# The four fp32 transposes of an attention step, placed singly between the score products

### What is the reference?

```python
def _gat_layer(x, W, adj):
    proj = x @ W
    Wh, Ws = jnp.split(proj, 2, axis=-1)
    scores = Wh @ Ws.T
    a = jax.nn.softmax(scores, axis=-1) * adj
    out = a @ Wh
    out = out + x
    return jax.nn.leaky_relu(out, NEG_SLOPE)
```

### What does the change do?

The helper `turn` is split, so that one transpose can be issued alone. `make_scores` takes the chunk to be transposed and puts one transpose behind each of its first four products; the last two products follow one another. The wait for the mask stands ahead of the first product. A step without score products transposes as it did.

```diff
+            def turn_block(par, c, src, j):
+                b = c % 2
+                return pe.transpose(TURN_BANKS[b][:, j * P:(j + 1) * P],
+                                    src[:, par, c * CW + j * P:c * CW + (j + 1) * P], ident[:])
+
             def turn(par, c, src):
-                b = c % 2
                 for j in range(TPC):
-                    ins = pe.transpose(TURN_BANKS[b][:, j * P:(j + 1) * P],
-                                       src[:, par, c * CW + j * P:c * CW + (j + 1) * P], ident[:])
+                    ins = turn_block(par, c, src, j)
                 ins.then_inc(turned, 1)
...
-                def make_scores(t, par, c, t2, wait=True):
+                def make_scores(t, par, c, t2, wait=True, between=None):
...
+                    block = 0
                     for half in range(DH):
-                        ins = three_passes(pe, SCORE_BANKS[c % 4][:, :],
-                                           (wht[:, par, 0, half, :], wht[:, par, 1, half, :]),
-                                           (ws_hi[:, half, key], ws_lo[:, half, key]),
-                                           half == 0, half == DH - 1)
-                    ins.then_inc(scores_made, 1)
+                        for part, moving in ((0, ws_hi), (0, ws_lo), (1, ws_hi)):
+                            ins = pe.matmul(SCORE_BANKS[c % 4][:, :], wht[:, par, part, half, :],
+                                            moving[:, half, key], start=half == 0 and part == 0 and moving is ws_hi,
+                                            stop=half == DH - 1 and part == 1)
+                            if half == DH - 1 and part == 1:
+                                ins.then_inc(scores_made, 1)
+                            elif between is not None and block < TPC:
+                                turned_block = turn_block(*between, S, block)
+                                block += 1
+                                if block == TPC:
+                                    turned_block.then_inc(turned, 1)
...
                     for c in range(CHUNKS):
-                        if more >= 1 and c < last_step_c:
-                            make_scores(t + 1, 1 - par, c + LEAD, t2 + par)
-                        if more == 2 and c >= last_step_c:
-                            make_scores(t + 2, par, c - last_step_c, t2 + 1)
+                        between = None
                         if c < CHUNKS - 1:
                             pe.wait_ge(masked, n + c + 2)
-                            turn(par, c + 1, S)
+                            between = par, c + 1
                         elif more:
                             pe.wait_ge(masked, n + CHUNKS + 1)
-                            turn(1 - par, 0, S)
+                            between = 1 - par, 0
+                        if more >= 1 and c < last_step_c:
+                            make_scores(t + 1, 1 - par, c + LEAD, t2 + par, between=between)
+                        elif more == 2:
+                            make_scores(t + 2, par, c - last_step_c, t2 + 1, between=between)
+                        elif between is not None:
+                            turn(*between, S)
                         multiply(n + c, par, c, g)
```

### What does the profiler show before the change?

The page is one execution under the profiler, slowest core; times in us unless marked ns, Lnnn a source line. Parts: engine busy times, 40 slices in busy tenths (PEclk is TensorE's granted clock), DMA queues, the critical chain, the costliest instruction groups (busy, mean ns, idle before and its releaser), DMA issues.

```text
span 2171.8 us, 39253 instructions
## 1 busy us (share of the span) xinstructions
PE 2098.9 (97%) x12160; PEld 1772.9 (82%) x12160; DVE 1262.3 (58%) x2683; ACT 1057.8 (49%) x2163; POOL 734.0 (34%) x556
## 2 busy tenths in 40 slices
PE   3999999999999999989999999999999997999999
PEld 2788888888888888868888888888888886777777
DVE  5666666666666666656666666666666665222122
ACT  3644444444444444555444444454544546544443
POOL 6044444444444444402444444444444442000000
PEclk9999999999999999999999999999999998999999
DMA  6844444444444444355444444444444445233332
GB/s 203 242 123 135 126 132 129 126 140 139 131 139 132 143 132 139 121 150 173 132 143 133 139 131 135 126 137 128 129 132 126 134 134 167 67 129 128 125 117 92
DMA packets 176278, 295.38 MB, mean 136 GB/s; under 512 B 13936, under 2 KB 101232, under 8 KB 176240
## 3 DMA queue, kind: packets, MB, share of 16 engines
q1 hardware_dynamic: 151280, 269.79, 40.4%
q10 hardware_dynamic: 24096, 22.03, 3.0%
q0 software_dynamic: 864, 3.15, 0.4%
HBM read 219.41 MB, written 75.50 MB: 136 GB/s over the span
## 4 chain that ended last, share of the span: by engine, by line
PE 93%; DVE 2%; DMA 2%; issue 1%; ACT 1%; SPq 1%; ACTq 0%; DVEq 0%
PE bank L1003 21%; PE bank L225 12%; PE bank L223 12%; PE bank L224 12%; PE bank L1176 11%; PE bank L1007 11%; PE bank L986 10%; PE bank L1163 3%; DMA hch<-h_dram 2%; SPq L292 1%; DVE stats L748 0%; PE bank L1020 0%; PE bank L1131 0%; PE bank L1038 0%; DMA x_all<-in_x_dram 0%
## 5 line engine op out<-in xcount | busy, mean ns | idle before, releaser
L452 POOL TENSOR_TENSOR S<-S,adj_ring 128x512 f32<-128x512 f32 x512 | 696.8, 1361 | 1055.2 <-ACT S L543 1055.2
L1003 PE MATMUL bank<-wh,pt 128*128 128x512 f32 x2048 | 744.2, 395 | 0.0
L488 ACT CAST pt<-bank 128x512 fp32r<-128x512 f32 x512 | 300.2, 586 | 818.0 <-PE bank L986 817.7
L1007 PE MATMUL bank<-wh,pt 128*128 128x256 f32 x2048 | 599.8, 298 | 3.7 <-DVE pt L763 3.5
L813 DVE TENSOR_SCALAR_CACHE_REDUCE S<-bank 128x512 f32<-128x512 f32 x512 | 351.6, 688 | 388.4 <-PE bank L225 386.1
L763 DVE TENSOR_TENSOR pt<-bank,pt 128x512 fp32r<-128x512 f32 x512 | 352.7, 689 | 148.5 <-ACT pt L488 148.5
L1003 PEld LDWEIGHTS bank<-wh,pt 128*128 128x128 f32 x2048 | 385.5, 188 | 63.7
L225 PE MATMUL bank<-ws_hi,wht 128*128 128x512 f32 x1024 | 399.9, 390 | 0.0
L224 PE MATMUL bank<-ws_lo,wht 128*128 128x512 f32 x1024 | 398.4, 389 | 0.0
L223 PE MATMUL bank<-ws_hi,wht 128*128 128x512 f32 x1024 | 398.1, 389 | 0.0
L1007 PEld LDWEIGHTS bank<-wh,pt 128*128 128x128 f32 x2048 | 386.9, 189 | 7.8 <-DVE pt L763 5.3
(11 more groups left out here) (93 smaller groups left out, 1381.2 us busy)
## 6 DMA issues: line engine op xcount, KB each, us to landing
adj_ring<-in_adj_dram SPq DMA_DIRECT2D x256, 512.0 KB, 4.1
adj_bf_dram<-adj_bf SPq DMA_DIRECT2D x128, 256.0 KB, 3.5
adj_bf_tile<-adj_bf_dram SPq DMA_DIRECT2D x32, 1024.0 KB, 5.3
wht<-wht_dram SPq DMA_DIRECT2D x64, 256.0 KB, 3.3
hch<-h_dram SPq DMA_DIRECT2D x16, 512.0 KB, 4.5
wht_dram<-wt_hi SPq DMA_DIRECT2D x32, 256.0 KB, 2.7
wht_dram<-wt_lo SPq DMA_DIRECT2D x32, 256.0 KB, 3.6
h_res<-h_dram SPq DMA_DIRECT2D x64, 128.0 KB, 3.2
```

Of the source, the lines that this page charges most:

```text
L452: pool.tensor_tensor(s, s, adj_ring[:, q, part * CW:(part + 1) * CW], ALU.mult).then_inc(masked, 1)
L488: act.copy(pt_hi[:, par, :], TURN_BANKS[par][:, :]).then_inc(pt_hi_ready, 1)
L1003: ins = pe.matmul(ACC_BANKS[par][:, :], pt_hi[:, b, col], wh[:, k, :, :].rearrange("p a d -> p (a d)"), start=k == 0, stop=k == TILES - 1)
L1007: ins = pe.matmul(ACC_BANKS[par][:, 0:D], pt_lo[:, b, col], wh_hi[:, k, :], start=False, stop=False)
```

### What were the times without the change?

| what | value |
|---|---|
| time, median of 3 (lowest to highest) | 2173.56 us (2172.73 to 2176.22) |
| span of the profiled execution | 2171.8 us |
| TensorE matmuls busy, share of the span | 2098.9 us, 97% |
| TensorE weight loads busy | 1772.9 us, 82% |
| VectorE, ScalarE, GpSimd busy | 58%, 49%, 34% |
| TensorE busy between 500 and 900 us, within the loop | 400.00 of 400.00 us |
| granted clock of TensorE there | 1.00 |
| TensorE's share of the chain that ended last | 93% |

### What was expected?

TensorE, never idle in the loop, was taken as the bound. Per step 4 x 0.116 replaces 3 x 0.110 + 0.116, 0.018 us more, about 9 us over 496 steps; less a part for rounding, 2179 us, range 2171 to 2189.

### Did it help?

New time over old: 1.0115, so slower.

| | time, median us | span of the profiled execution, us |
|---|---|---|
| before | 2174.81 (2172.73 to 2176.22) | 2171.8 |
| changed | 2199.22 (2198.14 to 2202.24) | 2197.1 |

The ratio is 1.0115 with a 95% interval of 1.0101 to 1.0129: slower by 1.15%, 24.4 us, outside the range of 2171 to 2189 us.

A forecast was written before the change was run, and what follows sets the result against it.

The forecast's parts named there:

- TensorE sets the time, without idling: Attention loop: TensorE busy 400.00 of 400.00 us, so only distances between starts on TensorE count; a step lasts 3.19 us.
- a single transpose between products costs a little more than one in a group: Score products: 0.116 us ahead of a product against 0.110 ahead of a transpose; 0.018 us more a step, about 9 us.
- the load sets what a transpose costs: Transposes on TensorE: each waits for the next weight load, which starts only once the matmul before has started; 0.11 to 0.12 us.
- all other products keep their price: Rest of a TensorE step: score products stay at 0.227 us each and multiply pairs at 0.23 plus 0.12; no change counted.
- the sooner full bank changes nothing: Bank of transposed chunks: full about 0.45 us sooner, which frees nothing that TensorE waits for.
- The rival: Transposes: both loads hide behind long products, a transpose costs 0.067 us, 87 us go, time 2086; chance under one in ten.

### Why was the prediction right on the direction and wrong on the size?

The changed kernel takes 2199.2 us where 2174.8 was measured before, ratio 1.0115. The cause is the order of the matmuls on TensorE; the two other things that the change moves, the wait for the mask and the signal that the bank is full, were moved alone and cost nothing. The loss has two parts: places where a product stands directly ahead of and behind a transpose (about 14 us), and everything else on TensorE in a step, above all a multiply (the eight products of the transposed chunk with Wh) that no longer starts behind the transposes (about 11 us).

**That TensorE sets the time, without idling: right.** It was busy 400 of 400 us before and after. The step grew from 3193.3 to 3244.5 ns, and 51.2 ns in each of the 490 steps that have score products gives 25.1 us, the whole loss. The prediction counted 496 such steps, which changes none of its terms by more than 1.3%.

**That a single transpose between products costs a little more than one in a group: right in kind, the price too low.** The prediction read 0.116 us for a transpose ahead of a product and 0.110 for one ahead of a transpose, both set by the next weight load. It so priced three more places where a product follows a transpose at 6 ns each, 18 ns a step, 9 us. With one transpose behind each of the last four products, so that the last is followed by the multiply as before, the kernel took 2188.1 us (ratio 1.0060, interval 1.0043 to 1.0076) and its step 26.7 ns more: 8 to 9 ns a place, 13 us. So these places alone give the direction, and it was no luck. What was left out shows in the trace of the kernel before: by the ends, the pair of products behind the transposes takes 351.8 ns in place of 346.7, which is what the prediction tried to price, but the product ahead of them also takes 229.7 ns in place of 226.7. The two make 8.1 ns a place.

That the load sets what a transpose costs has a test of its own. With fp32r transposes a transpose took 60 ns in place of 109, but a transpose and the product behind it took 342 ns in place of 344. In both kernels the load of the product starts with the transpose and not earlier, and the next load starts 108 to 110 ns later if it is for a product (133 if it is for a transpose). Since loads between transposes are 108 ns apart as well, it isn't shown that the load makes the 8 ns of a place; where these lie is open. The Trainium skill, page "TensorE: Matmul & The Clock Gate", section "LDWEIGHTS (loading the stationary operand)", puts a load at its columns over 1.2, which is 107 ns for 128 columns. The 108 ns agree with it, although a load's own record spans 0.14 to 0.19 us; but between four fp32r transposes together the loads started 87 ns apart, so the page's figure is not a floor there.

**That all other products keep their price: wrong, and this is the step that failed.** The prediction took 0.227 us for every score product and 0.35 us for every pair of the multiply as fixed and moved only the transposes between them; for this it gave no reason. They are not fixed. With all four transposes together, but behind the fifth product instead of the sixth, there is still just one place where something follows the transposes, and the kernel took 2189.2 us (1.0066, 1.0049 to 1.0083). The step gained 33 ns, 16 of them in the multiply and 11 in the first two products of the next step. With the group behind the first product it took 2193.1 us (1.0080). In the changed kernel this part is what the places leave of 51.2 ns. The second to fifth products gained 32.9 ns; less the 5.1 ns that the multiply's first pair paid before for standing behind the transposes, 27.8 ns or 14 us are the places'. The rest, 23 ns or 11 us, is 14.9 in the multiply, 4.4 in the sixth product, 2.8 in the first and 1.2 in the transposes. Why a multiply that starts behind a product runs longer (by 9 to 21 ns in the five orders that were measured, 15 here) isn't known. The other engines' timing isn't the reason as far as it was moved: with the group behind the first product, ScalarE's copy of the bank ran 1.28 us later within the step and every matmul kept its pace to 0.1 ns.

**That the sooner full bank changes nothing: right.** With the group behind the first product, giving the signal late moved ScalarE's copy by 1.28 us within the step and the step stayed at 3240.0 ns.

**The rival, that all loads hide behind the long products and a transpose costs 67 ns: wrong.** fp32 transposes cost 109 ns in the group and singly. In fp32r the group did get cheaper, by 66.6 ns a step (2140.2 us), not by the 176 that a price by the number of columns would give.

So the forecast of slower held. Its 2179 us missed by 20 us, since the sum had 9 us of 25 and was taken down to 5 for the rounding of the rows it was read from, where the truth lay above. Of the rest, 4 to 5 us is a place's price without the product ahead of the transpose, and 11 us is the term it didn't have: the other products of the step.

### What carries over to other kernels?

On a TensorE that never idled, the price of an instruction depended on its neighbours. Of the six orders measured here with fp32 transposes, the cheapest kept the four short transposes together and directly ahead of the multiply, where they stood before; putting long products around each one hid nothing, since a transpose cost the 108 ns of the load behind it either way. A sum of "the same instructions in another order" should carry one to two percent of the stretch as its uncertainty, since here the same 18 matmuls took from 3193 to 3244 ns by order alone. A chain of waits that changes from the engine to issue and a foreign releaser is no proof of a cost; moving the wait alone is a cheap test of it.

### What did the runs show of the hardware?

- The pace of back-to-back 512-column fp32r products has more than one value at the full clock: 226.7 ns in a run of them, 230 to 237 in a step whose order was changed, also behind another product. It is no noise: with the group behind the first product, 186 of 187 steps between 300 and 1000 us took 3240 ns and one 3239. The changed kernel's steps run through a few values from 3235 to 3255. The Trainium skill, page "TensorE: Matmul & The Clock Gate", gives in its section "Back-to-back issue gap" 518 cycles for 512 columns, which is 216 ns at 2.4 GHz, and about 131 ns for a sustained stream; no average here came under 226 ns.
- The lengths that repeat are whole multiples of 6.67 ns: 226.7 (34), 346.7 for a pair of 256 and 512 columns (52), and steps of 3126.7 (469), 3193.3 (479), 3220.0 (483), 3226.7 (484) and 3240.0 (486). So a change of order moves such a step by whole units; why isn't shown.
- A 128x128 transpose took 109 ns in fp32 wherever it stood, and 60 (singly) to 88 ns (the third of a group) in fp32r.
- A wait that the sequencer meets on a register instruction holds it until the semaphore comes (38 ns after the mask's end). Where the wait sits on a weight load, that load ran 2.3 to 2.9 us (median) behind the mask's end and no holding is seen. Neither cost time here.
